# Rows by Wo in two products of full depth, in the turning banks; long products and contexts alternating in the dense banks; maxima ahead of key remainders

## The chip, the cores and the metric

The kernel runs on one core of a Trainium2 chip. The metric is device time in microseconds of one execution. The core has a matrix engine (TensorE, PE in the profile, its weight loads PEld), and VectorE (DVE), ScalarE (ACT) and GpSimd (POOL), which run their own streams of instructions; SyncE (SP) issues the DMAs. The streams meet only at semaphores. Matrix products are written to PSUM, eight banks of 128 partitions x 512 float32.

## The reference

x is 16 sequences of 1024 rows of 512, float32. In short:

```python
def layer1(x):                      # 16 heads of 32, U = 45
    y = layernorm(x)
    Q, K, V = y @ Wq.T + bq, y @ Wk.T + bk, y @ Wv.T + bv      # per head
    scores = Q @ K[idx_k].T * scale                            # 45 sampled keys
    M = scores.max(-1) - scores.mean(-1)
    top = top_k(M, 45)                                         # per head
    ctx_top = softmax(Q[top] @ K.T * scale) @ V
    ctx = mean of V in every row, with rows top replaced by ctx_top
    return ctx @ Wo.T + bo
x = x + layer1(x)
x = x + real(ifft(fft(layernorm(x)) @ w)) + bias               # one real 512 x 512 matrix
```

## The kernel before

**Number format.** Large products take float32 operands split into a high and a low part in TensorE's rounded format (HI, LO). A product of two split operands is three passes (HI HI, HI LO, LO HI) accumulated in PSUM (`three_pass`, L1037, its matmuls at L1043). ScalarE makes the high part by copying, VectorE the low part by subtracting.

**A batch** (one sequence; all 16 in one stream, written out by hand) has on TensorE: eight query products (`q`) with the sampled scores; eight V products (`v`), while VectorE finds the 45 largest of each head in six rounds of 8; eight key products (`k`, 64-row halves); and a loop over eight pairs of heads p. For a pair: `qk` (scores of the 90 chosen queries against all keys), `row_max`, `exps` and `weights` (softmax, on VectorE, ScalarE, ScalarE), `p_turn` (the probabilities turned, in two halves), `pv` (the context, 92 columns: 90 rows, the mean and a spare), `delta_of` (context less the mean, split in HI and LO, VectorE), `project_rows` (`r`: the 92 rows by the pair's 64 columns of Wo), `o_rows_out` (ScalarE copies them from PSUM) and `scatter` (GpSimd adds them in HBM to the rows of x that they belong to). The pairs overlap: in turn p of the loop TensorE does qk(p+1), p_turn(p), pv(p-1), r(p-2), then keys or a Fourier tile. The Fourier tiles (`f`, one matrix product by the combined matrix, with `x2` turns before) are those of the sequence before this one and are spread over V part and loop; from p = 4 the next sequence's x is turned too (`nx`). `KEYS_AT`, `NEXT_AT`, `FOURIER_AT` (L102 to L104) say at which p.

**PSUM banks.** Four belong to scores. Two are the dense banks (`q`, `v`, `k` from 2 on, `f`, `pv`, `r`), two the turning banks (all turns: `x`, `q`, `qt`, `p`, `nx`, `x2`). Both are rings (`Ring`, L349): the order of their uses is written in `turn_order` (L298) and `dense_order` (L313), a use takes the bank of its place modulo 2, and TensorE waits until the use two places before was read (`taken_of`, L384: which semaphore tells it). So a use is late if the reader of the use two before is late. A ring starts each batch with the uses that ended the last.

**Weights of Wo.** `W["o"]` holds HI and LO, four column tiles of 512 columns; a pair takes 64 of the 128 partitions, so `project_rows` (L1136) is three products of depth 64, with `delta` as weights (92 columns) and 512 moving columns.

**Where the steps are.** TensorE's order ahead of the loop is at L1282, ScalarE's at L994, VectorE's at L1608; `k_out` (L951) and `k_lo` (L1564) take a key product out, high and low part, in that order, and `norm2` (L876) normalises a tile of the second layer.

## Time and profile before

| | |
|---|---|
| median of 3 runs | 2596.29 us (2595.77 to 2602.08) |
| profiled execution | 2596.8 us |
| its span, first to last instruction | 2594.7 us |
| busy: TensorE, weight loads | 2423.0 us (93%), 1944.5 us (75%) |
| busy: VectorE, ScalarE, GpSimd | 1567.3 (60%), 1275.1 (49%), 1112.2 (43%) us |
| mean granted TensorE clock | 0.989 of full |
| DMA | 281.70 MB, mean 109 GB/s |

A group's busy time merges overlapping instructions, and matmuls overlap, so the mean duration of one times their number is more than the time they take; the distance from one start to the next is what one costs. An idle time in brackets belongs to the engine just before that instruction, with what ended it.

### The profile page before, as it was taken

How to read it: one execution, taken by the hardware profiler on the slowest of the kernel's cores; microseconds unless marked ns; L12 is line 12 of the kernel's file. 1: busy time of each engine (PE TensorE's matmuls, PEld its weight loads, DVE VectorE, ACT ScalarE, POOL GpSimd, SP SyncE). 2: the span in 40 equal slices, each digit the busy share in tenths (PEclk: the TensorE clock that was granted, in tenths of full speed). 3: DMA queues.
4: the chain of work that ended last, by engine and by line, in shares of the span. 5: the costliest groups of instructions: out<-in, count | busy, mean ns of one | idle time of the engine just before them, and what ended most of it. 6: DMA issues, size and time to landing. Idle time of an engine off the chain costs nothing. (4 is left out here: it accounts for less than half of the span.)

```text
span 2594.7 us, 38282 instructions
## 1 busy us (share of the span) xinstructions
PE 2423.0 (93%) x13376; PEld 1944.5 (75%) x13376; DVE 1567.3 (60%) x3301; ACT 1275.1 (49%) x2111; POOL 1112.2 (43%) x1496
## 2 busy tenths in 40 slices
PE   6988999999999999999999999999999999999995
PEld 5776878777787877778787777878777787877873
DVE  2465665657566575756657575665757566575653
ACT  2436363544636355463645536364553636445361
POOL 2112544435344453534445363443535344353435
PEclk8999999999999999999999999999999999999997
DMA  4533334342533434244343424435243443424313
GB/s 133 188 100 58 111 109 121 107 121 62 135 112 112 118 115 116 67 125 119 108 126 111 99 86 118 119 109 129 94 110 97 117 116 109 125 76 112 103 36 114
DMA packets 185573, 281.70 MB, mean 109 GB/s; under 512 B 30639, under 2 KB 101423, under 8 KB 184359
## 3 DMA queue, kind: packets, MB, share of 16 engines
q1 hardware_dynamic: 164423, 252.40, 30.5%
q0 software_dynamic: 20960, 26.85, 7.6%
q8 instruction: 109, 1.79, 0.3%
q14 instruction: 81, 0.66, 0.1%
HBM read 184.59 MB, written 161.68 MB: 133 GB/s over the span
## 5 line engine op out<-in xcount | busy, mean ns | idle before, releaser
L665 POOL TENSOR_SCALAR vep<-mv 128x1 f32<-128x1 f32 (+1 forms) x262 | 52.8, 202 | 823.6 <-DVE mv L1334 813.7
L1043 PE MATMUL dense<-xT,w_q 128*128 128x512 f32 x1536 | 386.0, 400 | 3.4 <-ACT q_phase L893 1.7
L1043 PE MATMUL dense<-w_v,xT 128*128 128x512 f32 x1536 | 374.4, 396 | 12.3 <-ACT v_rows L934 12.3
L1043 PE MATMUL dense<-w_g,x2T 128*128 128x512 f32 x1440 | 357.1, 397 | 16.1 <-DVE k_pairs L1573 11.5
L1043 PEld LDWEIGHTS dense<-w_v,xT 128*128 128x128 f32 x1536 | 281.5, 188 | 71.8 <-ACT v_rows L934 15.6
L1043 PEld LDWEIGHTS dense<-w_g,x2T 128*128 128x128 f32 x1440 | 264.5, 188 | 92.1 <-DVE k_pairs L1573 14.2
L1043 PEld LDWEIGHTS dense<-xT,w_q 128*128 128x128 f32 x1536 | 279.9, 189 | 67.4 <-ACT q_phase L893 7.9
L697 POOL DMA_INDIRECT x_rows<-q_phase,sidx x128 | 200.8, 1569 | 290.3 <-ACT q_phase L893 156.9
L1043 PE MATMUL dense<-xT,w_k 128*128 128x512 f32 x1152 | 288.6, 399 | 20.1 <-DVE dtmp L1445 20.1
L1043 PEld LDWEIGHTS dense<-xT,w_k 128*128 128x128 f32 x1152 | 210.4, 189 | 78.2 <-DVE dtmp L1445 34.9
L1573 DVE SCALAR_TENSOR_TENSOR k_pairs<-dense,bk_c,k_pairs 64x512 fp32r<-64x512 f32 x192 | 143.9, 750 | 169.8 <-ACT k_pairs L961 167.4
L1494 DVE TENSOR_REDUCE mval<-score 128x8 f32<-128x360 f32 x256 | 134.1, 524 | 130.8 <-PE score L1185 130.6
L718 POOL TENSOR_TENSOR x<-x,fb_b 128x512 f32<-128x512 f32 x120 | 161.5, 1351 | 109.5 <-ACT xn L808 109.5
L1343 DVE TENSOR_TENSOR xT<-turn,xT 128x512 fp32r<-128x512 f32 x128 | 88.5, 691 | 192.9 <-ACT xT L803 192.9
L976 ACT ACTIVATE prob<-score,negmax 90x1024 f32<-90x1024 f32 x128 | 142.4, 1113 | 123.3 <-DVE negmax L1594 122.9
L1132 PE MATMUL dense<-pT,v_rows 128*64 128x92 f32 x2048 | 190.4, 246 | 0.0
L906 ACT ACTIVATE q_phase<-dense,bq_c 128x512 f32<-128x512 f32 x128 | 87.7, 685 | 204.8 <-PE dense L1043 204.8
L1132 PEld LDWEIGHTS dense<-pT,v_rows 128*64 128x64 f32 x2048 | 167.1, 137 | 19.2 <-issue 9.2
L1185 PE MATMUL score<-q_phase 128*128 128x184 f32 x1024 | 180.6, 319 | 0.8 <-ACT q_phase L906 0.8
L990 ACT ACTIVATE prob<-prob,cst,psum_ 90x1024 f32<-90x1024 f32 x128 | 158.8, 1241 | 29.7 <-DVE psum_ L1600 26.5
L710 POOL TENSOR_TENSOR x<-x,row_b 128x512 f32<-128x512 f32 x120 | 162.8, 1357 | 17.0 <-DMA row_b<-x_rows 7.8
L1185 PEld LDWEIGHTS score<-q_phase 128*128 128x128 f32 x1024 | 162.9, 190 | 6.1 <-ACT q_phase L906 1.2
(133 smaller groups left out, 4251.8 us busy)
## 6 DMA issues: line engine op xcount, KB each, us to landing
stage<-in_x SPq DMA_DIRECT2D x128, 256.0 KB, 2.8
q_rows<-q_phase SPq DMA_DIRECT2D x128, 256.0 KB, 2.4
x<-x_rows SPq DMA_DIRECT2D x120, 256.0 KB, 2.8
out<-x SPq DMA_DIRECT2D x120, 256.0 KB, 2.0
q_phase<-x_rows SPq DMA_DIRECT2D x64, 256.0 KB, 2.9
prob<-x_rows SPq DMA_DIRECT2D x60, 256.0 KB, 3.8
row_b<-x_rows SPq DMA_DIRECT2D x16, 256.0 KB, 6.3
zero_rows<-x SPq DMA_DIRECT2D x2, 1024.0 KB, 6.3
```

The source lines that it names most:

```text
L697: pool.indirect_dma_start(x1_rows[:, :], bass.IndirectOffsetOnAxis(ap=sidx2[0:HM, p:p + 1], axis=0), o_rows[0:HM, p % 2, :], None, compute ...
L710: pool.tensor_tensor(x1[:, t % 4, :], x1[:, t % 4, :], row_b[:, :], ALU.add).then_inc(row_added, 1)
L718: pool.tensor_tensor(x1_of(t, end), x1_of(t, end), fb_b[:, :], ALU.add).then_inc(fb_added, 1)
L906: nc.scalar.activation(q_e[:, n % 2, :], d.bank[:, :], ACT.Identity, bias=bq_c[:, n % 4:n % 4 + 1]).then_inc(qT_ready, 1)
L976: nc.scalar.activation(prob[0:HU, p % 2, :], score[0:HU, 2 * (p % 2):2 * (p % 2) + 2, :], ACT.Exp, bias=negmax[0:HU, p % 2, 1:2], scale=SCALE,
L990: nc.scalar.activation(prob[0:HU, p % 2, :], prob[0:HU, p % 2, :], ACT.Identity, scale=psum_[0:HU, p % 2, 1:2], bias=cst[0:HU, C_NEGL:C_NE ...
L1043: m = mm(dst, l, r, start=(n == 0), stop=(n == len(todo) - 1))
L1132: m = mm(u.bank[64 * e:64 * e + 64, 0:HW], v_rows[:, t, p * 2 * DK:(p + 1) * 2 * DK], pT[:, p % 2, t, 0:HW], start=(t == 0), stop=(t == LT ...
L1185: m = mm(score[:, use % 4, k * SW:(k + 1) * SW], q_e[:, n % 2, (2 * b + k) * P:(2 * b + k + 1) * P], kbd[:, g, :], start=True, stop=True)
L1343: v.tensor_tensor(lo, u.bank[:, :].rearrange("p (c l) -> p c l", c=CT)[:, :, 0:lo.shape[-1]], hi.bitcast(F32), ALU.subtract).then_inc(done, 1)
L1494: v.tensor_reduce(mslot, s[:, :, 0:4 * U].rearrange("p t (h u) -> p t h u", h=4), AX_X, ALU.max).then_inc(m_max, 1)
L1573: m = v.scalar_tensor_tensor(kp[to, slot, cols_], bank[r_, :], bk_c[r_, g:g + 1], kp[r_, slot, cols_].bitcast(F32), ALU.add, ALU.subtract)
```

## The change

It has four parts.

1. The rows by Wo. One tensor `wo_pairs` takes the place of `W["o"]`: for each pair 128 partitions by 512, one half of the partitions holding HI of the pair's 64 rows of Wo, the other half LO. `delta` holds its HI part in both halves of the partitions, and its LO part too. So two products of depth 128 (delta HI, delta LO) give all four partial products. `delta_of` has one copy and one subtraction more; both halves of `wo_pairs` are built with an instruction each on ScalarE and VectorE.
2. The rows leave the dense ring for the turning ring, behind the `nx` turn of each p. In the dense ring from pv(0) on `pv` and `k` or `f` alternate, until pv(7).
3. Order ahead of the loop: key remainders 0 and 1 ahead of the other spreads of queries, scores of pair 0 ahead of query turns 1 and 2, key copy 3 ahead of weights(0), key copy 4 behind the copies of p_turn(0). In the loop the copies and remainders of keys 5, 6, 7 move from the end of turn p to the start of turn p+1 (on VectorE behind the maximum), and `recip` goes ahead of `delta_of`.
4. norm(1) of the second layer moves on ScalarE from before the V copies to behind V copy 1.

```diff
-        W = {n: sb(f"w_{n}", [P, 2, CT, D], F32R) for n in ("q", "k", "v", "o")}
+        W = {n: sb(f"w_{n}", [P, 2, CT, D], F32R) for n in ("q", "k", "v")}
+        wo_pairs = sb("wo_pairs", [P, NP_, D], F32R)
...
@@ turn_order, for each p @@
                     o += [("nx", n) for n in NEXT_AT.get(p, ())]
+                if p >= 2:
+                    o.append(("r", p - 2))
                 o += [("x2", t + 1) for t in FOURIER_AT.get(p, ()) if t + 1 < LT] * left
-            return o
+            return o + [("r", NP_ - 2), ("r", NP_ - 1)]
@@ dense_order: the same entries removed @@
...
@@ ScalarE, weight @@
+                    for e in range(2):
+                        r_ = slice(64 * e, 64 * e + 64)
+                        m = nc.scalar.activation(wo_pairs[r_, e:NP_:2, :], wstage()[r_], ACT.Copy)
...
@@ ScalarE, batch @@
                 qrow_out(7)
-                if not first:
-                    norm2(i - 1, 1, part)
...
-                v_out(0), v_out(1), left_hi(0)
+                v_out(0), v_out(1), left_norm(1), left_hi(0)
...
-                k_out(0), k_out(1), qt_out(0), qt_out(1), k_out(2)
-                exps(0), qt_out(2), weights(0), k_out(3), qt_out(3), exps(1), weights(1), k_out(4)
-                pT_out(0)
+                k_out(0), k_out(1), qt_out(0), k_out(2), qt_out(1)
+                exps(0), qt_out(2), k_out(3), weights(0), qt_out(3), exps(1), weights(1), pT_out(0), k_out(4)
                 left_hi(4)
                 for p in range(1, NP_):
+                    for n in KEYS_AT.get(p - 1, ()) if p >= 2 else ():
+                        k_out(n)
                     pT_out(p)
...
-                    for n in KEYS_AT.get(p, ()):
-                        k_out(n)
...
@@ TensorE @@
             def project_rows(i, p, u):
-                for n, (a, b) in enumerate(((HI, HI), (HI, LO), (LO, HI))):
-                    m = mm(u.bank[0:HW, :], delta[r_, g % 2, a, :], W["o"][r_, b, g, :], start=(n == 0), stop=(n == 2))
-                m.then_inc(dense_full, 1)
+                for a in (HI, LO):
+                    m = mm(u.bank[0:HW, :], delta[:, p % 2, a, :], wo_pairs[:, p, :], start=(a == HI), stop=(a == LO))
+                m.then_inc(turn_full, 1)
...
-                k_proj(0), k_proj(1), qt_turn(0), qt_turn(1), k_proj(2)
+                k_proj(0), k_proj(1), qt_turn(0), k_proj(2)
                 qk(0)
-                qt_turn(2)
+                qt_turn(1), qt_turn(2)
...
@@ VectorE, delta_of @@
-                v.tensor_copy(delta[r_, g % 2, HI, :], dtmp[r_, :]).then_inc(delta_hi, 1)
+                v.tensor_copy(delta[r_, e, HI, :], dtmp[r_, :])
+                v.tensor_copy(delta[to, e, HI, :], dtmp[r_, :]).then_inc(delta_hi, 1)
                 dve.wait_ge(delta_hi, i * NP_ + (p + 1))
-                v.tensor_tensor(delta[r_, g % 2, LO, :], dtmp[r_, :], delta[r_, g % 2, HI, :].bitcast(F32),
+                v.tensor_tensor(delta[r_, e, LO, :], dtmp[r_, :], delta[r_, e, HI, :].bitcast(F32), ALU.subtract)
+                v.tensor_tensor(delta[to, e, LO, :], dtmp[r_, :], delta[r_, e, HI, :].bitcast(F32),
                                 ALU.subtract).then_inc(delta_ready, 1)
...
@@ VectorE, batch @@
-                spread_q(0), spread_q(1)
-                k_lo(0)
-                spread_q(2), spread_q(3)
-                k_lo(1)
-                qt_lo(0), qt_lo(1)
-                left_bn(5)
-                row_max(0), k_lo(2), qt_lo(2), recip(0), row_max(1), qt_lo(3), k_lo(3), recip(1), k_lo(4)
+                spread_q(0)
+                k_lo(0), k_lo(1)
+                qt_lo(0)
+                spread_q(1), spread_q(2), spread_q(3)
+                row_max(0), qt_lo(1), left_bn(5), k_lo(2), recip(0), qt_lo(2), row_max(1), k_lo(3), qt_lo(3), recip(1), k_lo(4)
                 left_out(3), left_lo(4)
                 for p in range(1, NP_):
                     if p < LAST_P:
                         row_max(p + 1)
-                    delta_of(i, p - 1, Dn("pv", p - 1))
+                    for n in KEYS_AT.get(p - 1, ()) if p >= 2 else ():
+                        k_lo(n)
                     if p < LAST_P:
                         recip(p + 1)
+                    delta_of(i, p - 1, Dn("pv", p - 1))
...
-                    for n in KEYS_AT.get(p, ()):
-                        k_lo(n)
```

## Rows read from the trace of the kernel before

**Rows 1.** Busy time of each engine in one middle batch (window, length, engines, clock).

```profile
core 0: us, PE busy (x) PEld busy (x) DVE busy (x) ACT busy (x) POOL busy (x), PEclk, DMA share, GB/s
1315.39:1468.02 152.63, 146.26 (x817) 117.44 (x816) 95.61 (x202) 77.78 (x129) 68.97 (x92) 1.00 0.39 110
```

**Rows 2.** TensorE's waits over the span: us in total, times, longest us.

```profile
PE dense L1043 <- DVE dtmp L1445: 24.6, 47, 0.7
PE turn L1273 <- DVE x2T L1461: 13.6, 45, 0.5
PE dense L1043 <- ACT v_rows L934: 12.3, 14, 1.0
...
PE score L1242 <- DVE rsel L1558: 10.9, 16, 4.7
```

**Rows 3.** Timeline of TensorE, loop of one batch: start us, us, instructions, idle before.

```profile
1422.64 3.02 PE L1043 MATMUL dense<-xT,w_k 128*128 128x512 f32 x12 [0.69 <-DVE dtmp L1445]
1425.50 1.09 PE L1263 MATMUL score<-k_pairs,qtT 128*90 128x512 f32 x4
1426.43 0.78 PE L1273 MATMUL turn<-cst,prob 90*128 90x90 f32 x8
...
1430.28 3.02 PE L1043 MATMUL dense<-xT,w_k 128*128 128x512 f32 x12 [0.56 <-DVE dtmp L1445]
1433.13 1.08 PE L1263 MATMUL score<-k_pairs,qtT 128*90 128x512 f32 x4
...
1440.90 0.60 PE L1053 MATMUL turn<-cst,xn 128*128 128x128 f32 x4
1441.25 1.17 PE L1263 MATMUL score<-k_pairs,qtT 128*90 128x512 f32 x4
...
1444.85 0.66 PE L1053 MATMUL turn<-cst,stage 128*128 128x128 f32 x4
1445.43 0.93 PE L1142 MATMUL dense<-w_o,delta 64*92 64x512 f32 x3
...
1466.31 1.79 PE L1142 MATMUL dense<-w_o,delta 64*92 64x512 f32 x6
```

**Rows 4.** Timeline of TensorE's weight loads, the same batch.

```profile
1425.27 0.85 PEld L1263 LDWEIGHTS score<-k_pairs,qtT 128*90 128x90 f32 x4
```

**Rows 5.** Timelines of ScalarE and VectorE in turn p = 2; group of a delta subtraction.

```profile
1417.93 1.38 ACT L961 ACTIVATE k_pairs<-dense,bk_c 64x512 fp32r<-64x512 f32 x2 [0.92 <-PE dense L1043]
...
1419.35 1.51 DVE L1573 SCALAR_TENSOR_TENSOR k_pairs<-dense,bk_c,k_pairs 64x512 fp32r<-64x512 f32 x2 [2.57 <-ACT k_pairs L961]
1420.89 1.22 DVE L1591 TENSOR_REDUCE negmax<-score 90x1 f32<-90x1024 f32 x1
...
L1449 DVE TENSOR_TENSOR delta<-dtmp,delta 64x92 fp32r<-64x92 f32 x128 | 31.9, 249 | 4.4
```

**Rows 6.** V part of the batch: timelines of TensorE and VectorE.

```profile
1360.85 3.01 PE L1043 MATMUL dense<-w_v,xT 128*128 128x512 f32 x12 [0.87 <-ACT v_rows L934]
...
1361.81 0.69 DVE L1461 TENSOR_TENSOR x2T<-turn,x2T 128x512 fp32r<-128x512 f32 x1 [1.10 <-ACT x2T L803]
```

**Rows 7.** Key part ahead of the loop: timeline of TensorE.

```profile
1387.90 5.73 PE L1043 MATMUL score<-xT,w_k 128*128 128x512 f32 x24
...
1398.12 1.16 PE L1263 MATMUL score<-k_pairs,qtT 128*90 128x512 f32 x4 [0.79 <-DVE qtT L1605]
...
1407.32 3.06 PE L1043 MATMUL dense<-w_g,x2T 128*128 128x512 f32 x12 [0.77 <-DVE k_pairs L1573]
```

**Rows 8.** Before the first batch: timelines of ScalarE and VectorE.

```profile
97.96 1.89 ACT L799 ACTIVATE w_o<-prob 128x2048 fp32r<-128x2048 f32 x1
...
99.88 2.29 DVE L1377 TENSOR_TENSOR w_o<-prob,w_o 128x2048 fp32r<-128x2048 f32 x1 [1.11 <-ACT w_o L799]
```

**Rows 9.** First batch, behind the wait for `rsel`: timeline of TensorE.

```profile
171.95 8.48 PE L1043 MATMUL score<-xT,w_k 128*128 128x512 f32 x24
```

**Rows 10.** The scatter's line L697: durations in ns, and time to landing, min/median/max.

```profile
L697 POOL DMA_INDIRECT x_rows<-q_phase,sidx x128: 1515/1566/1642, 209.9 to 2540.7; - x128
...
DMA to landing us min/median/max: 4.3/4.6/6.4
```

More of the change, by code:

```diff
@@ L330, in dense_order @@
                     o += [("f", FOURIER_AT[p][0])] * left
-            return o + [("r", NP_ - 2), ("r", NP_ - 1)]
+            return o
         MIDDLE, AFTER = [[] for _ in range(8)], [[] for _ in range(8)]
@@ L391, in taken_of @@
                 ("d", "pv"): lambda: (dtmp_ready, i * NP_ + (n + 1)),
-                ("d", "r"): lambda: (o_rows_ready, i * NP_ + (n + 1)),
+                ("t", "r"): lambda: (o_rows_ready, i * NP_ + (n + 1)),
                 ("d", "f"): lambda: (out_ready, i * LT + (n + 1 - LT)),
@@ L415, in turn_use @@
                 free = taken_of("t", prev, i)
-            elif part == "end":
-                free = taken_of("t", ("p", LAST_P, n), LAST)
-            elif part == "first" or n == 1:
+            elif part == "first":
                 free = taken_of("t", ("x", 2 + n), i)
             else:
-                free = taken_of("t", ("p", LAST_P, 1), i - 1)
+                free = taken_of("t", TURNS.orders[part_of(i == 1, False)][n - 2] if part != "end" else
+                                TURNS.orders["last"][n - 2], i - 1)
             return Use(turn[TURNS.bank(key, part)], free, turn_full, TURNS.at(key, i, part) + 1)
@@ L440, in dense_use @@
             else:
-                free = taken_of("d", ("r", NP_ - 2 + n), i - 1)
+                free = taken_of("d", DENSE.orders[part_of(i == 1, False)][n - 2] if part != "end" else
+                                DENSE.orders["last"][n - 2], i - 1)
             return Use(dense[DENSE.bank(key, part)], free, dense_full, DENSE.at(key, i, part) + 1)
@@ L798, in weight @@
                 act.wait_ge(weight_in, 16 * (n + 1))
-                nc.scalar.activation(W["kqvo"[n]][:, HI], wstage(), ACT.Copy).then_inc(weight_hi, 1)
+                if n < 3:
+                    m = nc.scalar.activation(W["kqv"[n]][:, HI], wstage(), ACT.Copy)
+                else:
+                    for e in range(2):
+                        r_ = slice(64 * e, 64 * e + 64)
+                        m = nc.scalar.activation(wo_pairs[r_, e:NP_:2, :], wstage()[r_], ACT.Copy)
+                m.then_inc(weight_hi, 1)
             def hi_of_turn(u, dst, done):
@@ L887, in o_rows_out @@
             def o_rows_out(i, p, part):
-                key = "r", p
-                act.wait_ge(dense_full, dense_use(key, i, part).full_at)
+                u = turn_use(("r", p), i, part)
+                act.wait_ge(turn_full, u.full_at)
                 if p >= 2:
                     act.wait_ge(scattered, i * 16 * NP_ + 16 * (p - 1))
-                nc.scalar.activation(o_rows[0:HM, p % 2, :], dense[DENSE.bank(key, part)][0:HM, :],
+                nc.scalar.activation(o_rows[0:HM, p % 2, :], u.bank[0:HM, :],
                                      ACT.Copy).then_inc(o_rows_ready, 1)
@@ L1303, in batch @@
                     if p >= 2:
-                        project_rows(i, p - 2, Dn("r", p - 2))
+                        project_rows(i, p - 2, T("r", p - 2))
                     for n in KEYS_AT.get(p, ()):
@@ L1374, in weight @@
             def weight(n):
-                w = "kqvo"[n]
                 dve.wait_ge(weight_hi, n + 1)
-                v.tensor_tensor(W[w][:, LO], prob[:, :, :].rearrange("p a (b n) -> p (a b) n", n=D),
-                                W[w][:, HI].bitcast(F32), ALU.subtract).then_inc(weight_lo, 1)
+                staged = prob[:, :, :].rearrange("p a (b n) -> p (a b) n", n=D)
+                if n < 3:
+                    w = "kqv"[n]
+                    m = v.tensor_tensor(W[w][:, LO], staged, W[w][:, HI].bitcast(F32), ALU.subtract)
+                else:
+                    for e in range(2):
+                        r_, to = slice(64 * e, 64 * e + 64), slice(64 - 64 * e, 128 - 64 * e)
+                        m = v.tensor_tensor(wo_pairs[to, e:NP_:2, :], staged[r_], wo_pairs[r_, e:NP_:2, :].bitcast(F32),
+                                            ALU.subtract)
+                m.then_inc(weight_lo, 1)
             up, down = slice(1, FH - 1), slice(D - 1, D // 2, -1)
@@ L1441, in delta_of @@
             def delta_of(i, p, u):
-                g, r_ = p // 2, slice(64 * (p % 2), 64 * (p % 2) + 64)
+                e = p % 2
+                r_, to = slice(64 * e, 64 * e + 64), slice(64 - 64 * e, 128 - 64 * e)
                 dve.wait_ge(dense_full, u.full_at)
```

11 lines of the change are left out of this document (3 added, 8 removed).

## The prediction, made before the changed kernel was run

> **What bounds the kernel now.** I read the page first: 2594.7 us of span; the profiled execution took 2596.8 us, 2.1 more, and the median of the runs is 2596.29. Then the busy times by stretch: a middle batch takes 152.63 us, of which TensorE is busy 146.26 at full clock, VectorE 95.6, ScalarE 77.8 [rows 1]. Fourteen batches are of this kind; the first has no Fourier tiles, the last no next batch. Then TensorE's waits [rows 2]: small, each repeated once to three times a batch. Last the timeline of one batch, engine by engine, since TensorE's time can only be taken away if VectorE and ScalarE follow. The loop is TensorE-bound with short stops, except in the V part: there TensorE arrives at `rsel` before VectorE, whose chain of maxima has only one gap.
>
> **The products of rows by Wo.** At the batch's end two sets of three products of depth 64 take 1.71 us (1466.31 to the batch's end at 1468.02), 0.85 a set; the turn before a set takes 0.58 (1444.85 to 1445.43) where the same four turns take 0.35 elsewhere (1440.90 to 1441.25) [rows 1, 3]. Some 0.15 of that I put on the change from 128 rows to 64: 1.0 us a set. The new products are of full depth, 92 columns of weights and 512 moving. The nearest row has four score products of 90 columns, 1425.50 to 1426.43, 0.2325 each [rows 3]. Two take 0.465: 0.535 less. The two sets at the end have 0.11 of entry between them and become 0.93: 0.89 less. Per batch 6 x 0.535 + 0.89 = 4.1 us. Upper bound of the cost of a new set: the shallow products' own rate (0.283) with the entry kept, 0.72, so 0.28 saved. I take 0.465, since depth, columns and type are those of the score products.
>
> For a full-depth product the weight load is the doubt. The loads of the score products start at 1425.27, while the key product before them runs from 1422.64 to 1425.66 [rows 3, 4]; so they are hidden. The Trainium skill (TensorE: Matmul & The Clock Gate, The mechanism) says that a load overlaps running products only when the row group differs. By that rule nothing would be hidden here; the trace disagrees with it, and what it would cost is rival (c).
>
> **VectorE's added work.** One copy and one subtraction a pair more. A small one takes 0.25 [rows 5]; back to back they start some 0.15 apart, so `delta_ready` comes 0.3 later (bounds 0.2 and 0.5). The rows wait a whole turn of the loop for it, which hides it; without that cover it would be 0.3 x 128 = 38 us.
>
> **V part.** The second layer's norm(1) moves behind the first two V copies on ScalarE. Now V tile 2 starts at 1360.85, 1.1 late, because the copy that frees its bank is queued behind that norm [rows 6]. TensorE gains 1.1 there and hands most of it back at `rsel`. What counts is VectorE: it was idle 1.10 before the x2T of tile 0, at 1361.81 [rows 6]. ScalarE can now give that after V copy 1 (from 1359.57), the norm (0.7) and its own copy (0.6): 1361.4. Gain 0.4 a batch (bounds 0 and 1.1).
>
> **Key part before the loop.** `rsel` is kept at 1387.4, where k_proj(0) starts half a microsecond later [rows 7]; k_proj(0) and (1) end at 1393.5 as now. A key copy on ScalarE takes 1.4, its remainder on VectorE 1.5, a row maximum with its scaling 1.44 [rows 5]. k_lo(1) now follows at once on its copy: 1396.6; qt_lo(0) 1396.85; first scores at 1396.9 where they start at 1398.12 [rows 7]. The scores take 1.0, k_proj(3) runs 1398.0 to 1400.8, qk(1) to 1401.8. VectorE: maximum to 1399.5, small work and statistics to 1400.6, k_lo(2) to 1402.1. k_proj(4) waits 0.35 for that bank and ends at 1405.0. VectorE goes on: maximum(1) 1403.85, k_lo(3) 1405.4, qt_lo(3) 1405.65; the second half of p_turn(0) waits 0.3 for its bank. f(3) starts at 1406.15 instead of 1407.32 [rows 7]; its turn ends at 1409.35 instead of 1411.0 (a stop of 0.3 there goes too): 1.68 ahead.
>
> Then something is late. ScalarE does weights(1) to 1407.0, the copies of p_turn(0) to 1407.8 and only then k_out(4), 1409.2; VectorE k_lo(4) 1410.7, left_out(3) 1411.35, left_lo(4) 1412.0. p_turn(1) waits 1.25 for this x2T, where it waited 0.4. At pv(0) 0.85 is left of the lead.
>
> **Loop, p = 2 to 4.** A key product now waits for dtmp, 0.7 and 0.56, and the Fourier product of p = 4 0.28 [rows 2, 3], because contexts, rows and keys share two banks. Once they alternate it waits for the remainder of the keys before it instead. From the start of qk(p+1): scores done 1.1, maximum 2.5, k_lo 4.1. TensorE gets there now at 4.78 (1425.50 to 1430.28) with 0.56 of wait; without the wait and 0.535 that is 3.7. So 0.4 of wait stays, as VectorE does the maximum first, and the turn takes 4.1 + 2.85 = 6.96 against 7.63 (1425.50 to 1433.13): 0.67, and 0.8 for the one before, whose wait is 0.7. At p = 4 the next batch's x turn lies between and the wait nearly goes: 8.12 (1433.13 to 1441.25) becomes 7.35, 0.77. ScalarE has 6.3 us of work in such a turn of 6.96 (keys 1.4, pT 0.8, exponentials 1.3, q 0.2, weights 1.2, rows 0.6, norm 0.8): close, but under it.
>
> **p = 5 to 7.** The wait for x2T (0.24) stays; 0.55 in each of two turns, by the products. p = 7 with the end: 0.535 + 0.89 = 1.4. The rows' banks now belong to the turning ring. The second half of a p_turn waits for the row copy of the turn before, done at 6.0 of 6.96, and the next batch's first x turns for the last two copies, some 2 us ahead of them: no wait.
>
> **Sum.** 0.4 + 0.85 + 0.8 + 0.67 + 0.77 + 1.1 + 1.4 = 6.0 us a middle batch (period 146.6), x 14 = 84. Last batch: its last five scatters follow each other, so only what is won up to p = 5 counts, 4. First batch: the keys the same, two long waits (2.1 on pT, 1.3 on a row bank) shrink, its later turns are held by the softmax chain; 7 (bounds 3 and 12). Against it Wo's weights are built in two halves of 64 partitions with the same columns, ScalarE 1.89 twice and VectorE 2.29 twice [rows 8], and the last Fourier weights wait behind them: start 4 later, 5 with a slow clock after the gap. 2596.8 - 84 - 4 - 7 + 5 = 2506.8; from the median 2506.
>
> **Rivals.**
> (a) Only the products count; what the order of the work frees comes back as waits on VectorE and ScalarE: 4.1 x 16 = 66, less 4 at the start, 2534. For it: ScalarE's 6.3 of 6.96, and the x2T wait that grows threefold. Against: every other handover above has slack. 0.2.
> (b) The clock. After the long wait for `rsel` in the first batch the 24 key products took 8.48 us [rows 9], in a middle batch 5.73 [rows 7]: between the levels of 1.2 and 2.4 GHz. The new waits for `rsel` and at p_turn(1) are 1.2 each. If one of them drops the clock: 2.75 x 14 = 38, 2544. Against: the granted clock is 1.00 with the present stops [rows 1], and their sum falls. 0.08.
> (c) The loads of full-depth weights aren't hidden: a load of 92 columns takes 0.155 in the present sets (four of 90 columns stand in 0.85 with their products' spacing [rows 4]), and 0.155 + 0.2325 = 0.39 a product, 0.78 a set, so 0.22 saved instead of 0.535: 2.5 us a batch less, 2546. The load row speaks against it. 0.05. The skill's same page (Back-to-back issue gap) has 216 ns for 512 columns whatever the depth, by which a set would also lose just one product, 0.22; the shallow products' 0.283 disagrees.
> (d) Slower, by the turning banks. A row copy waits for the scatter two before it. A scatter is issued in 1.57 us and lands 4.3, 4.6, at most 6.4 us later [rows 10]: a cycle of 6.2, at most 8.0. It decides once the cycle exceeds the shortened turns of 7.0 to 7.7; it would then hold up the probabilities' turns, where before it held only dense banks. To undo 90 us it must be 0.94 over the new turns (7.3 on average) in six turns of every batch. At 8.5, six turns lose 1.2 each, 115 in all, 25 more than is won: 2622. Against: no turn of TensorE waits for a row copy now [rows 2]. 0.03.
>
> **Numbers.** The forecast has 0.62, (a) 0.2, (b) 0.08, (c) 0.05, (d) 0.03, still faster 0.02 (the remainder waits vanish too, 2490). The likeliest alone spans 2496 to 2520; the range reaches to (a): 2492 to 2538. A change under 0.3% (8 us) can't be told from none. Faster 0.95, same 0.02, slower 0.03.
>
> **What would show it.** Two row products a set, 0.23 apart, with the turn before them back at 0.35; no wait on dtmp, but 0.4 on k_pairs at k(6) and k(7); one wait of 1.2 for x2T a batch; `rsel` waits of 1.2; first scores 9.5 us after `rsel`; clock 1.00; period 146.6. It is wrong if the period is over 149, or if TensorE's turns wait for ScalarE's row copies.

## The result and the profile after

| | before | after |
|---|---|---|
| median of 4 runs, same chip | 2597.25 us | 2556.47 us (2551.88 to 2561.3) |
| ratio, 95% interval | | 0.984 [0.981, 0.986] |
| profiled execution, its span | 2596.8, 2594.7 us | 2552.4, 2550.4 us |
| mean granted clock | 0.989 | 0.980 |

The change saves 41 us where 90 were forecast; 2556 lies above the range. Two of the four runs after are at 2552 us with a mean granted clock of 0.980 and two at 2561 with 0.975; the profile is of one of the first two. Its head shows that TensorE's busy time falls by 47 us and VectorE's grows by 95. Of these 95, 58 are the second copy and subtraction of 128 pairs (0.20 and 0.25 each) and 37 the first copies, whose group grew from 27.1 to 64.2 us (see f4).

```profile
PE 2376.3 (93%) x13248; PEld 1942.7 (76%) x13248; DVE 1662.1 (65%) x3558; ACT 1275.4 (50%) x2112; POOL 1110.5 (44%) x1496
```

The same window as [rows 1] for two middle batches. The first is one of only two that keep the full clock; the other twelve are like the second.

```profile
1294.67:1443.19 148.52, 142.00 (x810) 116.45 (x809) 101.76 (x219) 77.61 (x129) 68.44 (x93) 1.00 0.40 113
1181.97:1332.03 150.06, 143.54 (x811) 117.63 (x809) 101.50 (x219) 77.60 (x128) 68.84 (x93) 0.99 0.40 112
```

Forecast was a period of 146.6. So each batch carries two losses: 1.9 us whatever the clock, and 1.5 more in twelve of fourteen. TensorE's waits, which answer [rows 2], name the first:

```profile
PE turn L1146 <- DVE qtT L1619: 31.6, 15, 2.1
...
PE turn L1277 <- DVE x2T L1475: 24.8, 45, 1.2
PE score L1246 <- DVE rsel L1572: 18.4, 16, 4.3
PE dense L1048 <- DVE k_pairs L1587: 11.5, 36, 0.6
```

The wait for `dtmp` is gone and those for x2T, `rsel` and `k_pairs` are those that the forecast listed. The first line it did not have: a row product (L1146, `project_rows`) waits for the low part of a query turn (`qt_lo`), once a batch, 2.1 us. Here it is on TensorE, at p = 4, in the batch that answers [rows 3]:

```profile
1409.31 1.08 PE L1267 MATMUL score<-k_pairs,qtT 128*90 128x512 f32 x4
1410.23 0.79 PE L1277 MATMUL turn<-cst,prob 90*128 90x90 f32 x8
1410.95 1.48 PE L1137 MATMUL dense<-pT,v_rows 128*64 128x92 f32 x16
1412.36 0.30 PE L1256 MATMUL turn<-cst,qx 90*128 90x90 f32 x1
1412.49 0.60 PE L1058 MATMUL turn<-cst,stage 128*128 128x128 f32 x4
1415.20 0.69 PE L1146 MATMUL turn<-wo_pairs,delta 128*92 128x512 f32 x2 [2.11 <-DVE qtT L1619]
1415.73 2.91 PE L1048 MATMUL dense<-w_g,x2T 128*128 128x512 f32 x12
```

and what VectorE does meanwhile:

```profile
1410.43 1.22 DVE L1605 TENSOR_REDUCE negmax<-score 90x1 f32<-90x1024 f32 x1 [0.92 <-PE score L1267]
1411.69 0.15 DVE L1608 TENSOR_SCALAR negmax<-negmax 90x1 f32<-90x1 f32 x1
1411.87 1.52 DVE L1587 SCALAR_TENSOR_TENSOR k_pairs<-dense,bk_c,k_pairs 64x512 fp32r<-64x512 f32 x2
1413.41 0.16 DVE L1614 RECIPROCAL psum_<-psum_ 90x1 f32<-90x1 f32 x1
1413.60 0.26 DVE L1457 TENSOR_TENSOR dtmp<-dense,cst 64x92 f32<-64x92 f32 x1
...
1414.90 0.25 DVE L1619 TENSOR_TENSOR qtT<-turn,qtT 128x90 fp32r<-128x90 f32 x1
```

The two turning banks are used in turn: pT(4) first half, pT(4) second half, query turn 7, the next batch's x turn, row product 2. The row product therefore gets the bank of query turn 7, which is free once VectorE has taken its low part. That instruction stands behind a maximum, a key remainder, a reciprocal and the whole of `delta_of`. TensorE has done the query turn at 1412.66 and is ready for the row product at about 1413.1; VectorE has the low part at 1415.15. Before the change the next user of this bank was the x2 turn behind a Fourier product of 3 us, so the same lateness on VectorE cost nothing.

The second loss stands in the next batch, in three windows of 2 us from the same stop; the columns are those of [rows 1], the clock third from the end, and two rows of TensorE follow.

```profile
1562.00:1564.00 2.00, 0.23 (x1) 0.23 (x2) 1.84 (x8) 1.42 (x2) 0.00 (x0) 0.91 0.73 157
1564.00:1566.00 2.00, 2.00 (x5) 1.47 (x5) 0.32 (x1) 0.59 (x1) 0.00 (x0) 0.50 0.06 24
1566.00:1568.00 2.00, 2.00 (x8) 1.63 (x7) 0.00 (x0) 0.00 (x0) 0.00 (x0) 0.74 0.00 0
...
1563.77 1.16 PE L1146 MATMUL turn<-wo_pairs,delta 128*92 128x512 f32 x2 [2.11 <-DVE qtT L1619]
1564.73 3.99 PE L1048 MATMUL dense<-w_g,x2T 128*128 128x512 f32 x12
```

After the stop the clock is at 0.50, that is 1.2 GHz and not 2.4. The two row products take 1.16 instead of 0.69 and the Fourier product 3.99 instead of 2.91: together the 1.5 by which such a batch is longer.

### The profile page after: what moved, and what is told of

Same layout as the page of the kernel before. It is cut to its first block and busy times, and to the rows that moved or that the text cites. A ratio compares the mean times of both kernels' runs of the same rounds, so it can differ in the third digit from the quotient of the medians.

```text
span 2550.4 us, 38284 instructions
## 1 busy us (share of the span) xinstructions
PE 2376.3 (93%) x13248; PEld 1942.7 (76%) x13248; DVE 1662.1 (65%) x3558; ACT 1275.4 (50%) x2112; POOL 1110.5 (44%) x1496
## 5 line engine op out<-in xcount | busy, mean ns | idle before, releaser
L1048 PE MATMUL dense<-w_g,x2T 128*128 128x512 f32 x1440 | 368.5, 407 | 0.3 <-DVE k_pairs L1587 0.3
L1048 PEld LDWEIGHTS dense<-w_g,x2T 128*128 128x128 f32 x1440 | 280.6, 197 | 65.3 <-issue 0.9
L1605 DVE TENSOR_REDUCE negmax<-score 90x1 f32<-90x1024 f32 x128 | 155.6, 1216 | 47.2 <-PE score L1267 47.2
L940 ACT ACTIVATE v_rows<-dense 128x512 f32<-128x512 f32 x128 | 76.5, 598 | 200.6 <-PE dense L1048 200.6
```

The source lines that it names most:

```text
L1048: m = mm(dst, l, r, start=(n == 0), stop=(n == len(todo) - 1))
L1605: v.tensor_reduce(negmax[0:HU, p % 2, 0:1], score[0:HU, 2 * (p % 2):2 * (p % 2) + 2, :], AX_XY, ALU.max).then_inc(s_max, 1)
```

## The experiments

Each was timed in three rounds against the kernel before on the same chip (g4 was run once); e, f and g ran on three chips, so between the groups the ratios and the periods are compared. The median of the kernel before was 2599.6 us in the runs e, 2596.7 in f, 2599.2 in g. The period is the distance between the starts of the value parts of two middle batches. It is the safer measure, since the start of an execution varies: the first value product begins between 147.9 and 152.7 us in the ten traces (after, e1 to e3, f1 to f4, g2, g4) in which everything ahead of it is the same code.

**e1 and e2: take the stop away in two ways.** e1 moves one call on VectorE, with banks and TensorE's order as they are:

```diff
                     if p < LAST_P:
                         recip(p + 1)
+                    if p + 3 < NP_:
+                        qt_lo(p + 3)
                     delta_of(i, p - 1, Dn("pv", p - 1))
-                    if p + 3 < NP_:
-                        qt_lo(p + 3)
                     if p in (1, 2):
```

> The changed kernel with one edit: on VectorE qt_lo(p+3) stands ahead of delta_of(p-1). Theory A (the row product of p = 4 waits for its turning bank, last used by query turn 7, whose low part is queued behind five instructions of delta_of; and the slow clock after it is caused by that 2.1 us stop): the stop falls by delta_of's 1.3 us to 0.8, 1.3 x 15 = 19 us won, and with the shorter stop the clock stays at 2.4 GHz, another 1.5 x 12 = 18: 2556 to 2519. Rival B (the clock falls there for another reason, such as the loop's lower load as a whole): the stop shrinks, the clock still falls in the same batches: 2537. Rival C (the stop is only slack that the next wait takes over): no change, 2556.

Measured: 2515.86 us, ratio 0.968 [0.967, 0.970]; the stop is 0.8 (12.2 in 15), the period 147.2 to 147.4, and no middle batch has a lower clock. That is theory A in both halves; B and C are out. Of the 2.1 us, 1.3 go with `delta_of` out of the way; 0.8 stay, behind the maximum and the key remainder.

e2 moves query turn 7 behind the row product and the Fourier tile of p = 4, in the order of the banks and on TensorE, ScalarE and VectorE. On TensorE:

```diff
-                    if p + 3 < NP_:
+                    if p + 3 < NP_ - 1:
                         qt_turn(p + 3)
...
                     for t in FOURIER_AT.get(p, ()):
-                        left_f(t), left_x2(t + 1)
+                        left_f(t)
+                        if p + 3 == NP_ - 1:
+                            qt_turn(p + 3)
+                        left_x2(t + 1)
```

> The changed kernel with query turn 7 (TensorE's turn, ScalarE's copy, VectorE's remainder, and its place in the ring) moved behind the row product and the Fourier tile of p = 4, so that the row product waits for the probabilities' bank. Theory A: the 2.1 us stop is gone whole and with it the slow clock: 2.1 x 15 + 1.5 x 12 = 50 us, 2506, which is the forecast that left this stop out; period of a middle batch 146.4. Rival B (clock not caused by the stop): 2524. Rival C (another wait takes its place: query turn 7 is now late for the scores of p = 6, or the x2 turn waits for the row copy): over 2530.

Measured: 2505.15 us (2504.64 to 2507.46), 0.964 [0.963, 0.966]. The two timelines of TensorE at p = 4 are to be laid beside each other; this is e2, with its middle batch:

```profile
1385.13 1.08 PE L1271 MATMUL score<-k_pairs,qtT 128*90 128x512 f32 x4
...
1388.18 0.66 PE L1062 MATMUL turn<-cst,stage 128*128 128x128 f32 x4
1388.59 0.70 PE L1150 MATMUL turn<-wo_pairs,delta 128*92 128x512 f32 x2
1389.26 3.02 PE L1052 MATMUL dense<-w_g,x2T 128*128 128x512 f32 x12
...
1392.55 1.18 PE L1271 MATMUL score<-k_pairs,qtT 128*90 128x512 f32 x4
...
1307.82:1454.30 146.48, 142.09 (x811) 116.32 (x810) 101.79 (x219) 77.57 (x128) 68.83 (x93) 1.00 0.40 115
```

The row product starts with the x turn's end, the turn p = 4 takes 7.42 (1385.13 to 1392.55; forecast 7.35) and the period is 146.4 to 146.6. With this one stop gone the kernel lands on the sum of the prediction, 2506. That settles the cause of the miss, by e1 and e2 together. That the sum is hit within 1 us is in part luck: between the two traces the fourteen middle batches win 89.1 us and not 84, the first batch 4.1 and not 7, the last 3.0 and not 4.

**e3: is it the depth of the products?** Three products of depth 64, as before, in the new order and banks; the high part of delta by the low part of Wo is left out, replaced by a product of the same shape.

```diff
-                for a in (HI, LO):
-                    m = mm(u.bank[0:HW, :], delta[:, p % 2, a, :], wo_pairs[:, p, :], start=(a == HI), stop=(a == LO))
+                r_ = slice(64 * (p % 2), 64 * (p % 2) + 64)
+                for n, a in enumerate((HI, LO, LO)):
+                    m = mm(u.bank[0:HW, :], delta[r_, p % 2, a, :], wo_pairs[r_, p, :], start=(n == 0), stop=(n == 2))
```

> The changed kernel with three products of depth 64 a set again in the turning banks (HI, LO, LO of delta against the high part of Wo; the low part of Wo is left out, so that this term isn't computed). Prices part 1 inside the new order. Theory: a set costs 0.5 us more with its entry; at p = 2 and 3 the wait for the key remainder (0.31) hides a part: 0.2 x 2 + 0.5 x 4 + 0.85 = 3.3 us a batch, 52 in all, 2608. Rival: the products are hidden behind VectorE's and ScalarE's work anyway: under 2570.

Measured: 2578.06 us, 0.992 [0.990, 0.994]; periods 150.7 and, with the clock fallen, 152.3, against 148.5 and 150.1 after. So the depth is worth 2.2 us a batch in this order, not the 3.3 expected. The time rises less still, to 2578 and not 2608, because the clock falls in five middle batches only, where after it fell in twelve. Two of the six sets within the loop gain nothing here, since the next key product waits for its remainder anyway. And the last two sets run at once: six products in 0.93, the next product 0.86 after their start; a set alone takes 0.85 to the next start.

```profile
1458.10 0.93 PE L1147 MATMUL turn<-wo_pairs,delta 64*92 64x512 f32 x6
1458.96 3.02 PE L1048 MATMUL dense<-xT,w_q 128*128 128x512 f32 x12
```

One set lies in rows 0 to 63 of the array and the other in rows 64 to 127, in different banks. In the kernel before they could not overlap, since the second set waited for its bank:

```profile
1467.16 0.47 PEld L1142 LDWEIGHTS dense<-w_o,delta 64*92 64x92 f32 x3 [0.39 <-DVE x L1468]
```

**e4: the products alone.** The kernel before with full-depth products (`wo_pairs`, the longer `delta_of`), the old banks and the old order.

```diff
-                for n, (a, b) in enumerate(((HI, HI), (HI, LO), (LO, HI))):
-                    m = mm(u.bank[0:HW, :], delta[r_, g % 2, a, :], W["o"][r_, b, g, :], start=(n == 0), stop=(n == 2))
+                for a in (HI, LO):
+                    m = mm(u.bank[0:HW, :], delta[:, p % 2, a, :], wo_pairs[:, p, :], start=(a == HI), stop=(a == LO))
                 m.then_inc(dense_full, 1)
```

> The kernel before with part 1 alone: full-depth products of rows, wo_pairs and the longer delta_of, still in the dense banks and the old order. Theory: at p = 2, 3 and 4 the product behind the rows waits for dtmp on VectorE (0.69, 0.56, 0.28), so what the set saves there is waited away; only r(3), r(4), r(5) and the two at the end count: 0.5 x 3 + 0.85 = 2.35 a batch, 38 in all, start 5 us later: 2597 to 2564. Rival (the whole 4.1 us a batch counts): 2536. No stop of 2 us, so the clock stays full.

Measured: 2584.7 us, 0.994 [0.993, 0.996], period 151.1 to 152.5: 15 us, not 34. TensorE's first wait:

```profile
PE dense L1051 <- DVE dtmp L1461: 41.1, 47, 1.0
```

It was 24.6 [rows 2]. Most of what the products save at p = 2 to 4 is waited for at the same bank; so the new order is what makes part 1 worth its price. Of the rest, some goes at the batch's end, where the next batch's second query product now waits for a row copy (10.0 us in all). The start is later too, by 8.5 us in this trace (152.1 against 143.6), of which some is the variation named above.

**f1: the next wait in the list.** On e2, ScalarE's copy of key product 4 earlier.

```diff
-                exps(0), qt_out(2), k_out(3), weights(0), qt_out(3), exps(1), weights(1), pT_out(0), k_out(4)
+                exps(0), qt_out(2), k_out(3), weights(0), qt_out(3), exps(1), k_out(4), weights(1), pT_out(0)
```

> The kernel of e2 (query turn 7 behind the row product) with one more edit on ScalarE: the copy of key product 4 stands ahead of weights(1) and pT_out(0) and no longer behind them. In e2 the second half of p_turn(1) stops TensorE 1.18 us per batch for the low part of the x2 turn, which stands on VectorE behind the key remainder k_lo(4) and the Fourier output; k_lo(4) had waited 3.29 us for ScalarE's copy of key 4. Theory: the copy comes some 1.1 us earlier, the remainder with it, the x2 low part starts as soon as ScalarE's high part is there (at about +4.2 us after the Fourier product begins), and the stop falls to about 0.2: -1.0 x 15 = -15 us, 2505 -> 2490 (2486 to 2495), no fall of the clock. Rival: weights(1) and pT_out(0) end 1.4 us later, p_turn(1)'s first half or the first context product waits for them: no gain or a loss, 2503 to 2510.

Measured: 2494.01 us (forecast 2490), 0.960 [0.958, 0.962], period 145.5. TensorE's wait in `p_turn(1)` is 0.23, from 1.18:

```profile
1363.26 0.53 PE L1281 MATMUL turn<-cst,prob 90*128 90x90 f32 x4 [0.23 <-DVE x2T L1482]
```

The forecast's own account, k_out(4) behind weights(1) and the pT copies, was the right one for this wait.

**f2: the maxima behind the key remainders again.** On e2:

```diff
-                    if p < LAST_P:
-                        row_max(p + 1)
                     for n in KEYS_AT.get(p - 1, ()) if p >= 2 else ():
                         k_lo(n)
+                    if p < LAST_P:
+                        row_max(p + 1)
```

> The kernel of e2 with 'maxima ahead of key remainders' undone in the loop: VectorE runs k_lo(n) ahead of row_max(p+1). Theory (the prediction's own account of that edit): with the maxima first the remainder is 0.31 to 0.33 us late for the next key product at p = 2 to 4, 11.5 us in all; with the remainder first this wait goes, but exps(p+1) begins 1.5 us later, weights(p+1) with it, and p_turn(p+1) of the next step waits; since the slot of a key step is 7.0 us and the chain scores, row_max 1.4, exp 1.3, weights 1.25 takes some 4.5 of it, most of the delay is hidden and the kernel is the same to slightly faster: 2497 to 2506. Rival: the softmax chain ends last, each key step is longer by about 1 us: 3 x 15 = +45, 2550, with stops of TensorE for prob in p_turn.

Measured: 2565.43 us, 0.987 [0.985, 0.989]: some 60 us slower than e2, far from the 'same' that I expected and beyond the rival's 45. The wait for `k_pairs` does go. In its place the turn after it takes 7.78 us (1411.59 to 1419.37), and at p = 4 TensorE stops again, now for the low part of the next batch's x turn, which stands behind the delayed maximum:

```profile
1423.98 2.97 PE L1052 MATMUL dense<-w_g,x2T 128*128 128x512 f32 x12
1428.83 0.36 PE L1260 MATMUL turn<-cst,qx 90*128 90x90 f32 x1 [1.89 <-DVE xT L1354]
...
1428.00:1430.00 2.00, 1.17 (x6) 1.17 (x7) 1.60 (x4) 0.91 (x3) 0.00 (x0) 0.73 0.00 0
1430.00:1432.00 2.00, 2.00 (x9) 1.34 (x8) 0.90 (x2) 1.30 (x2) 0.47 (x1) 0.50 0.35 131
```

And the clock falls to 0.50, in eleven of the fourteen batches: periods 149.1 without and 150.2 to 150.4 with it, 146.45 in e2. So a stop of 1.84 to 1.89 us at another place does the same to the clock. The fourteen periods make 50 of the 60 us; the others lie in the first batch, where the same wait is 4.7 us, and in the start of the profiled execution (152.7 against 147.9).

**f3: the second layer's norm(1) ahead of the value copies again.** On e2:

```diff
                 qrow_out(7)
+                if not first:
+                    norm2(i - 1, 1, part)
...
-                v_out(0), v_out(1), left_norm(1), left_hi(0)
+                v_out(0), v_out(1), left_hi(0)
```

> The kernel of e2 with ScalarE's norm2(1) back ahead of the V copies, its place in the kernel before. It prices that part of the change alone: the V part took 33.98 us from its start to rsel in the changed kernel against 34.54 before. Theory: v_out(0) is 0.8 us late again and TensorE waits about 0.55 more per batch: +0.56 x 14 = +8, 2513 (2509 to 2516). Rival: the 0.56 came from elsewhere (the row products' end, the order of the banks), and the kernel stays at 2505.

Measured: 2516.19 us, 0.968 [0.966, 0.970]; the period is 147.02 against 146.46 on average, so this part of the change is worth 0.56 us a batch (the prediction had 0.4, this forecast 0.56), 7.9 us in fourteen. The medians are 11 apart; 4.0 of that is the start of the profiled execution (151.9 against 147.9). The wait for `v_rows` is back (11.9 us in 14) and that for `rsel` down to 10.1.

**f4 and g4: why the first copy of delta is stretched.** In the kernel after, the group of first copies has a mean of 501 ns where the kernel before had 212: 30 of the 128 take 1.27 to 1.91 us. Each of the long ones ends 0.07 us after one of GpSimd's additions of `fb_b`; after, VectorE first:

```profile
1406.89 1.58 DVE L1459 CAST delta<-dtmp 64x92 fp32r<-64x92 f32 x1
...
1406.55 1.84 POOL L720 TENSOR_TENSOR x<-x,fb_b 128x512 f32<-128x512 f32 x1
```

f4 changes the instruction form, on e2; g4 lets the copies read PSUM, on f1:

```diff
-                v.tensor_copy(delta[r_, e, HI, :], dtmp[r_, :])
+                v.tensor_tensor(delta[r_, e, HI, :], dtmp[r_, :], mask, ALU.mult)        # f4
+                v.tensor_tensor(delta[r_, e, HI, :], u.bank[r_, 0:HW], mask, ALU.mult)   # g4, with dtmp made after it
```

> The kernel of e2 with the two copies of delta_of (CAST, 64x92) issued as a product with the 0/1 mask that dtmp has already been multiplied with: the same values, another instruction form (TENSOR_TENSOR). In e2 the first copy takes 0.20 us in some steps and 1.3 to 1.6 us in others, those in which GpSimd's bias addition of 128x512 runs, which itself then takes 1.84 us and not 1.27. Theory: the copy form and GpSimd's addition shut each other out; as a product each copy takes 0.25 us whatever GpSimd does, and GpSimd's addition goes back to about 1.3 us. Rival: the stretch comes from the place in the schedule (a write that both make, the fp32r rounding), and the product is stretched as well. The time: the copies are not what TensorE waits for, so 2505 within 4 us either way; where the low part of a query turn or a key remainder behind it was late, up to 0.3 us per step less.

> The kernel of f1 with both high parts of delta made straight from the PSUM bank (product with the mask) and dtmp after them. f4 showed that the instruction form is not what stretches the first copy: as a TENSOR_TENSOR it took 1.42 and 1.79 us too, and each time it ended about 0.1 us after GpSimd's addition of fb_b. The dtmp product, which reads PSUM, ran at 0.24 us in the same moments. Theory: a VectorE instruction whose inputs all lie in SBUF waits for GpSimd's running addition, one that reads PSUM does not. Then the three products from PSUM take 0.25 us each whatever GpSimd does, and where its addition is still running the first subtraction (dtmp and delta, both in SBUF) is stretched in their place. Rival: what waits is the first write to delta, and the first product stays stretched. Time: within 4 us of 2494, since none of these is what TensorE waits for.

f4: 2509.63 us, 0.966 [0.964, 0.968], an interval that meets that of e2. The theory fell, in both halves. As a product the copy is stretched too (30 of 128, 1.42 to 2.13 us), and again ends with GpSimd's addition. And 15 of the 120 additions still take 1.84 to 1.87 us; so do 15 in the kernel before, where no copy is stretched, so that length isn't the copy's doing.

```profile
1379.53 1.42 DVE L1466 TENSOR_TENSOR delta<-dtmp,cst 64x92 fp32r<-64x92 f32 x1
...
1379.54 1.29 POOL L722 TENSOR_TENSOR x<-x,fb_b 128x512 f32<-128x512 f32 x1
```

g4: 2492.52 us in its one run. Here are all five of VectorE's instructions of one `delta_of`, and GpSimd's addition beside them:

```profile
1370.05 0.26 DVE L1465 TENSOR_TENSOR delta<-dense,cst 64x92 fp32r<-64x92 f32 x1
1370.32 0.25 DVE L1466 TENSOR_TENSOR delta<-dense,cst 64x92 fp32r<-64x92 f32 x1
1370.61 0.26 DVE L1467 TENSOR_TENSOR dtmp<-dense,cst 64x92 f32<-64x92 f32 x1
1370.90 0.86 DVE L1470 TENSOR_TENSOR delta<-dtmp,delta 64x92 fp32r<-64x92 f32 x1
1371.77 0.25 DVE L1471 TENSOR_TENSOR delta<-dtmp,delta 64x92 fp32r<-64x92 f32 x1
...
1370.35 1.29 POOL L722 TENSOR_TENSOR x<-x,fb_b 128x512 f32<-128x512 f32 x1
```

The three that read PSUM keep their 0.25 while the addition runs; the first with both inputs in SBUF ends 0.1 after the addition does (1371.76 and 1371.64). The stretch moved as g4 forecast. As a general rule its theory is too wide, though: in the trace of the kernel after VectorE instructions with one input, in SBUF, run beside such an addition at their usual time, as these statistics of a tile (0.68 us is their usual time):

```profile
1021.38 1.29 POOL L705 TENSOR_TENSOR x<-x,prob 128x512 f32<-128x512 f32 x1
1021.87 0.69 DVE L1335 BATCH_NORM_STATS2 bst<-stage 128x6 f32<-128x512 f32 x1
```

The Trainium skill (GPSIMD Engine Reference, Specifications) has GpSimd share its SBUF interfaces with VectorE and names contention with VectorE's instructions in a 2-port mode or with two SBUF inputs; f4 and g4 agree with its second case. That the plain copy, which has one input, falls under the first was not tried.

**g1, g2, g3: two more steps, on f1.** g1 takes the split of Wo out of the preamble:

```diff
-                if j == 6:
-                    weight(3)
                 for key in AFTER[j]:
                     first_work(key)
+            weight(3)              # ScalarE; VectorE's half stands behind next_bn(0) of the first batch
```

> The kernel of f1 (query turn 7 behind the row product, key copy 4 early) with the split of w_o moved at the start: ScalarE makes the high part after the last join of w_g, VectorE the low part inside the first batch's query part, and TensorE waits for it only at the first row product. In f1 as in the changed kernel the two split halves (3.81 us on ScalarE, 4.58 us on VectorE, against 1.89 and 2.29 of one full-width pass) stand before the last join, the first query product stands 5.8 us at its start and then runs at the low clock (4.65 us for what takes 3.00). Theory: both go: the first value product begins at about 143 us (147.9 in e2, 143.62 before), -5 us, 2494 -> 2489 (2486 to 2492). Rival: VectorE's 4.58 us now delay the low parts of x and the maxima of the query part and TensorE stops there instead: 2492 to 2497.

Measured: 2493.09 us, 0.959 [0.958, 0.961]: nothing that can be told from f1. The rival happened. The first query product starts at 103.22, where the kernels with the old start have it at 108.8 to 112.7, but VectorE's 4.6 us stand ahead of the maxima that free the score banks, and TensorE stops there:

```profile
103.22 3.31 PE L1051 MATMUL dense<-xT,w_q 128*128 128x512 f32 x12
...
136.16 2.79 PE L1194 MATMUL score<-q_phase 128*128 128x184 f32 x8 [5.74 <-DVE mval L1517]
```

VectorE is idle 6.94 us just before, from 122.8, for the DMA that `next_bn(0)` needs; ahead of that call the work might hide. It was not tried. The first value product begins at 150.6, not at 143, and in g3 at 150.8 against 149.8 in g2.

g2 takes the statistics of tile 4 out of the chain to `rsel`, with GpSimd's and ScalarE's share of them behind it:

```diff
-                    if r == 4:
-                        left_bn(4)
...
                 v.tensor_scalar(sidx2[0:HM, :], cols[0:HM], cst[0:HM, C_ROW0 + i:C_ROW0 + i + 1], None, ALU.add).then_inc(sidx_ready, 1)
+                left_bn(4)
```

> The kernel of f1 with the statistics of row tile 4 (BATCH_NORM_STATS2 and AGGREGATE, 0.67 + 0.18 us) moved on VectorE from inside the top-k chain of the value part to behind the sample indices, GpSimd's rstd2(4) from before the gathers to the middle of them, and ScalarE's norm2(4) from behind v_out(7) to behind the second query turn. In f1 TensorE waits 0.94 us per batch for rsel, the end of VectorE's top-k chain, and the statistics stand ahead of the last MAX8. Theory: rsel comes 0.88 us earlier and the wait nearly goes, index, gather and query turn 0 follow by as much: -0.87 x 15 = -13 us, 2494 -> 2481 (2477 to 2486). Rival: GpSimd's rstd2 between the gathers or ScalarE's norm2 ahead of exps(0) delays the softmax chain or query turns 4 to 7, and half or more of the gain is lost: 2487 to 2496.

> g1 and g2 together on f1. If both theories hold and the gains lie in different stages (the start, and the value part of every batch), they add: 2494 - 5 - 13 = 2476 (2472 to 2482). Rival: one of them fails, 2480 to 2490.

g2: 2480.78 us (2476.51 to 2482.22), 0.955 [0.953, 0.956], period 144.45, 1.0 less than f1. g3, with both: 2478.02 us (2476.05 to 2479.11), 0.953 [0.952, 0.955], not to be told from g2. That g3 lies in its range of 2472 to 2482 is luck, since its term of 5 for the start did not come. A middle batch of g2:

```profile
1296.08:1440.51 144.43, 141.94 (x811) 116.38 (x810) 101.34 (x219) 78.00 (x128) 68.54 (x93) 1.00 0.41 116
```

TensorE is idle 2.5 of 144.4 us. With g3 this is the fastest version: 118 us under the one before, and by the ratios (0.955 and 0.984) some 75 under the one after.

The theory of g2 left one thing out. `rsel` itself, a product of two inputs in SBUF, takes 1.93 us in f1 and after, where it begins while GpSimd adds, and 0.90 in all batches of g2, where the additions come earlier. Two rows of after, then two of g2:

```profile
1363.90 1.29 POOL L705 TENSOR_TENSOR x<-x,q_phase 128x512 f32<-128x512 f32 x1
1364.03 1.93 DVE L1572 TENSOR_TENSOR rsel<-top_f,cst 16x720 f16<-16x720 f32 x1
...
1326.33 1.29 POOL L714 TENSOR_TENSOR x<-x,row_b 128x512 f32<-128x512 f32 x1
1327.70 0.90 DVE L1580 TENSOR_TENSOR rsel<-top_f,cst 16x720 f16<-16x720 f32 x1
```

So `rsel` ends some 1.45 us earlier, counted from the start of the value part, and not 0.88. TensorE gains 1.0 of it, since it is itself ready no sooner. What the additions alone are worth was not tried.

## Why the prediction was wrong, by its steps

**The products.** Right in size. Four row products at the batch's end take 0.93 (1442.26 to 1443.19), as forecast; the loads are hidden and rival (c) is out. Within the loop a set takes 0.55 to the next start (1422.84 to 1423.39) and the turn before it 0.42, where 0.465 and 0.35 were forecast, but the Fourier product behind it is 0.10 shorter (2.76 against 2.86), so a turn wins the 0.55. One thing was wrong in the account: the 0.89 of the end was not the products' depth. With shallow products in the new banks the two sets overlap in 0.86 (e3). The saving there belongs to the banks.

**VectorE's added work.** 0.49 from start to start (copy 0.22, subtraction 0.27) where I took 0.3, at the edge of my bounds, and 1.1 to 1.7 more in the 30 steps of 128 in which GpSimd holds the first copy up, which is outside them. It was said that a whole turn of the loop hides it. That is true for the rows, but the same work stands ahead of `qt_lo`, and I gave it no term there.

**V part.** 0.56 from the value part's start to `rsel` (33.98 against 34.54), 0.56 by f3, forecast 0.4.

**Keys before the loop.** From `rsel`'s products (1366.01) to the first scores 9.47 us, forecast 9.5; the Fourier product of tile 3 at 1384.66 and the x2T wait of 1.19 before 1390.54, forecast 1.25. f1 confirms its cause. Of the lead, 0.97 is left behind turn 1 (forecast 0.85).

**p = 2 and 3.** The turns take 7.01 and 7.00 (1395.30, 1402.31, 1409.31), forecast 6.96, with 0.31 and 0.32 of wait for the remainder, forecast 0.4.

**p = 4, the step that failed.** "At p = 4 the next batch's x turn lies between and the wait nearly goes: 8.12 (1433.13 to 1441.25) becomes 7.35". The dense bank's wait does go, but the turn takes 9.53 (1409.31 to 1418.84). I had asked of the turning ring who waits for the row copies, the new occupants, and never whose bank the row product itself takes. The forecast put this handover at nothing without having looked at it. It had the numbers: it moved `k_lo` and the reciprocal ahead of `delta_of` and lengthened `delta_of`, and `row_max`, `k_lo`, the reciprocal and `delta_of` in front of `qt_lo(7)` (1.4 + 1.5 + 0.2 + 1.3) run from 1410.43 to 1414.90, 1.8 us past the moment at which TensorE is ready. The runs show in its place a wait of 2.11 us for `qt_lo(7)` in every batch but the last, 31.6 us in all, and the lower clock behind it; e1 and e2 take both away. "Against: every other handover above has slack" is where rival (a) was argued down with a handover that had not been looked at.

**The clock, rival (b).** Its mechanism was right, its place wrong. I had it at the waits of 1.2, behind which the clock falls in no middle batch; behind the stop of 2.1 it did in twelve of fourteen.

**p = 5 to 7, the ends, the start.** The turns p = 5 and 6 take 7.66 and 7.86 (8.25 and 8.43 before: 0.59 and 0.57 won, forecast 0.55 each), p = 7 with the end 8.83 (10.09 before: 1.26 won, forecast 1.4). The last batch is 3.8 us shorter (forecast 4). The start is 4.9 later (forecast 5), which is luck in part, since it varies by almost as much between traces of the same code. The first batch wins 4.7, not 7: the stop is in it too, and one of 2.29 behind the second query product of the next batch.

**The sum.** From the value part of batch 1 to that of batch 15 the kernel before takes 2139.5 us and the one after 2098.8: 40.7 saved, forecast 84. Two batches of the kernel after without the fall average 148.59: 1.99 over 146.6, in fourteen batches 27.9. The other twelve average 150.13, 1.54 more each: 18.5. The batches before average 152.82, 0.19 over the one that I had read: 2.7 back. 84 - 27.9 - 18.5 + 2.7 = 40.3. In the batch of [rows 1] against the one with the full clock, p = 4 alone is 2.18 off (1.41 lost where 0.77 was to be won); every other term is within 0.2 of its forecast. "It is wrong if the period is over 149" was the right tell-tale.

Of the rivals (a) gave 2534 for what the order would not give back; measured was a wait on VectorE, as it said, but one of 2.1 in one place and not a general one, and e2 shows that the rest of the middle batch comes as forecast. (d) did not occur in the middle batches: none of their turns waits for ScalarE's row copies. Once, behind the first batch, it did, by the mechanism that (d) names: the row copy waited for a scatter to land (ScalarE idle 4.82 us), and TensorE's turn for the row copy.

```profile
249.54 1.09 PE L1058 MATMUL turn<-cst,stage 128*128 128x128 f32 x4 [2.29 <-ACT q_phase L901]
```

## What to carry to other kernels

When a result is moved into another ring of buffers, ask of each user of that ring, at each place where its order changes, who used the same bank two before, which engine frees it and what stands ahead of that instruction; the moved operation itself is one of these users. A product of 3 us between two uses of a bank is cover that nobody wrote down: when a shorter operation takes its place, every late handover behind it comes into the open. And where TensorE has almost no slack, cost a new stop of 2 us at up to 1.7 times its length (2.1 + 1.5 here), because the clock may fall behind it.

## What the runs showed of the hardware

- A stop of TensorE of 2.11 us was followed by a fall of the granted clock to 0.50 in 12 of 14 middle batches (after), one of 1.84 to 1.89 us in 11 of 14 (f2), but in e3, with the same stop and shallower products, in 5 of 14. Stops of 0.8 (e1) and 1.2 (after, e1, e2) in these batches were followed by none. In the first batch, with several stops close together, the clock fell at shorter ones too: in the kernel before at one of 1.32 us (242.76; 0.66 of full from 242 to 244, 0.50 from 244 to 246). The fall costs 1.1 us (f2) to 1.6 us (e3) each time. What decides between fall and none stays open.
- Two sets of three products of depth 64, one in the upper and one in the lower half of the array's rows and in different banks, take 0.86 us together, where one alone takes 0.85 (e3). Four full-depth products for the same two sets took 0.93. So here depth 128 gains nothing where two half-depth sets are neighbours.
- Some VectorE instructions are held until a running GpSimd addition of 128x512 ends. Held were the copy of `delta` (0.20 became 1.27 to 1.91 us in 30 of 128, after) and products and differences with two inputs in SBUF (0.25 became 1.42 to 2.13, f4; 0.25 became 0.68 to 1.14, g4; `rsel` 0.90 became 1.93 in 15 of 16 batches, after). Not held were the ones that read PSUM (0.25, g4) and, with one input of 128x512 in SBUF, the statistics (0.69 inside an addition, 0.68 without, after). For the copies of `delta` the time hardly depends on it: f4 and g4 stand beside e2 and f1 within the intervals (g4, once, 2492.5 against 2494.0). `rsel` ends the chain for which TensorE waits 0.94 us a batch after, so there it should count; no run changed it alone (g2 moved both the additions and the statistics).
